# Placing a kernel's products and projections at other steps of an eight-step unit, and moving three evictions from VectorE to ScalarE and GpSimd

**Profiler page.** The page is one execution under the profiler, slowest core; times in us unless marked ns, Lnnn a source line. Parts: engine busy times, 40 slices in busy tenths (PEclk is TensorE's granted clock), DMA queues, the critical chain, the costliest instruction groups (busy, mean ns, idle before and its releaser), DMA issues.

```text
span 434.5 us, 7584 instructions
## 1 busy us (share of the span) xinstructions
PE 389.1 (90%) x2472; PEld 119.7 (28%) x2472; DVE 359.3 (83%) x639; ACT 320.0 (74%) x630; POOL 227.6 (52%) x363
## 2 busy tenths in 40 slices
PE   5739999999899999999899999999999989988973
PEld 4312122222323223322223232322232222222213
DVE  2447899999898998999798999899899989999114
ACT  1220078888788888888788888888888888988960
POOL 4662566457645765566656765476556534400200
PEclk9965579999999999999999999999999999999995
DMA  8250132014520452125311451045211541111021
GB/s 237 48 122 14 39 81 85 30 35 124 124 71 19 115 162 69 39 78 142 101 55 59 124 143 55 15 125 152 69 41 52 143 119 35 54 51 58 30 71 44
DMA packets 38204, 35.07 MB, mean 81 GB/s; under 512 B 10420, under 2 KB 31156, under 8 KB 37940
## 3 DMA queue, kind: packets, MB, share of 16 engines
q1 hardware_dynamic: 37300, 33.79, 27.8%
q10 hardware_dynamic: 864, 0.79, 0.9%
HBM read 9.53 MB, written 10.48 MB: 46 GB/s over the span
## 4 chain that ended last, share of the span: by engine, by line
PE 50%; DVE 23%; issue 7%; DMA 7%; SPq 7%; ACT 3%; POOL 2%; POOLq 0%; ACTq 0%
PE ps_pv L565 18%; DVE neg_max L835 17%; PE ps_max L545 11%; PE ps_exp L556 9%; SPq L281 6%; DMA den<-pv_spill 5%; PE ps_exp L499 4%; DVE qk L812 2%; ACT probs L712 2%; PE ps_exp L514 2%; DVE turned L798 1%; PE ps_exp L467 1%; SPq L339 1%; PE ps_max L473 1%; DVE rden_c L819 1%
## 5 line engine op out<-in xcount | busy, mean ns | idle before, releaser
L835 DVE TENSOR_REDUCE neg_max<-ps_max 128x1 f32<-128x512 f32 x512 | 319.3, 682 | 25.6 <-PE ps_max L545 23.4
L712 ACT ACTIVATE probs<-ps_exp 128x512 f32<-128x512 f32 x512 | 275.1, 607 | 48.4 <-PE ps_exp L556 47.9
L545 PE MATMUL ps_max<-k_stack,q_stack 64*128 64x512 bf16 x512 | 170.0, 399 | 21.1 <-DVE neg_max L835 16.5
L556 PE MATMUL ps_exp<-q_stack,k_stack 64*128 64x512 bf16 x512 | 161.4, 386 | 0.5 <-ACT probs L712 0.2
L565 PE MATMUL ps_pv<-probs,vals 128*32 128x512 f32 x1024 | 136.7, 606 | 1.0 <-ACT probs L712 0.6
L556 PEld LDWEIGHTS ps_exp<-q_stack,k_stack 64*128 64x128 bf16 x512 | 36.1, 93 | 139.2 <-ACT probs L712 103.7
L545 PEld LDWEIGHTS ps_max<-k_stack,q_stack 64*128 64x128 bf16 x512 | 36.3, 94 | 71.6 <-DVE neg_max L835 63.7
L1021 POOL TENSOR_TENSOR attnT<-num,rden 128x512 f32<-128x512 f32 x7 | 8.9, 1266 | 40.6 <-DMA rden<-rden_spill 40.6
L565 PEld LDWEIGHTS ps_pv<-probs,vals 128*32 128x32 f32 x1024 | 20.2, 108 | 35.5 <-issue 21.2
L939 POOL TENSOR_TENSOR max_cols<-neg_max,zeros 128x16 bf16<-128x16 f32 x32 | 7.0, 219 | 41.9 <-DVE neg_max L835 41.9
L819 DVE RECIPROCAL rden_c<-den 128x64 f32<-128x64 f32 (+1 forms) x8 | 4.4, 551 | 25.1 <-DMA den<-pv_spill 25.1
(11 more groups left out here) (110 smaller groups left out, 346.5 us busy)
## 6 DMA issues: line engine op xcount, KB each, us to landing
pv_spill<-pv SPq DMA_DIRECT2D x31, 256.0 KB, 2.1
k_stack<-parts SPq DMA_DIRECT2D x48, 128.0 KB, 2.5
q_stack<-parts SPq DMA_DIRECT2D x42, 128.0 KB, 2.5
x_in<-x_dram SPq DMA_DIRECT2D x8, 256.0 KB, 2.9
out_dram<-y SPq DMA_DIRECT2D x8, 256.0 KB, 2.4
num<-pv_spill SPq DMA_DIRECT2D x7, 256.0 KB
rden<-rden_spill SPq DMA_DIRECT2D x7, 256.0 KB
q_stack<-zeros_dram SPq DMA_DIRECT2D x10, 128.0 KB, 3.5
```

What stands on the lines that cost most here:

```text
L545: mm(dve_bank("scores", m, g)[:, :], q_stack[b % 2][at, pair, qt * P:(qt + 1) * P], k_stack[b % 2][at, pair, :], start=True, stop=True).th ...
L556: mm(act_bank("exp", t, g)[:, :], k_stack[b % 2][at, pair, kt * P:(kt + 1) * P], q_stack[b % 2][at, pair, :], start=True, stop=True).then_ ...
L712: activation(probs[:, t % STEPS, g, :], act_bank("exp", t, g)[:, :], ACT.Exp, scale=SCALE).then_inc(act_taken, 1)
L835: vec.tensor_reduce(neg_max[unit % 2][:, g, c // T, c % T:c % T + 1], dve_bank("scores", m, g)[:, :], AX_X, ALU.max, negate=True).then_inc ...
```

**Starting point.**

| | before |
|---|---|
| median of 3 runs | 437.46 us (437.44 to 438.44) |
| profiled execution, its own time | 436.28 us |
| its span | 434.5 us |
| TensorE busy | 389.1 us (90%) |
| VectorE busy | 359.3 us (83%) |
| ScalarE busy | 320.0 us (74%) |
| GpSimd busy | 227.6 us (52%) |
| granted clock, mean of the run | 0.95 |

**Task.**

```python
xn = ln(x)                                  # x: (8, 512, 128)
cq, ckv = xn @ Wd_q, xn @ Wd_kv             # 128 -> 64
query = cq @ Wu_q + rope(cq @ Wq_r)         # 16 heads of 8
key   = ckv @ Wu_k + rope(xn @ Wk_r)
value = ckv @ Wu_v
attn  = softmax(query @ key.T / 12)         # 8 x 16 x 512 x 512, by head
a = (attn @ value) @ Wo
xr, xk = mu_r*xn + (1-mu_r)*shift(xn), mu_k*xn + (1-mu_k)*shift(xn)
f = sigmoid(xr @ W_r.T) * (relu(xk @ W_k.T)**2 @ W_v.T)
out = x + a + f
```

**Change tried.** The four products of a unit stand at its steps 3, 6, 7 and 9 instead of 3, 5, 7 and 9 (9 is step 1 of the next unit). In steps 5 and 6 of a unit, the product and the projections are issued between the two score tiles for the maxima, and ScalarE takes the projections between the two exponentials. The table `AT` has other steps, `FIRST_AT` gives batch 0 its own for some jobs, and the transposition of the maxima is one step earlier. For batches 1 to 7 the turned rows, the keys and the queries go to ScalarE's banks; ScalarE adds the bias, and GpSimd multiplies by the cosines or adds the rotated rows, each in an operation of its own. Keys and queries of batch 0 stay on VectorE. The diff, cut; `keys` and `queries` change as `turn` does, and the body of `projections(t)` on TensorE and on ScalarE issues each job that is due at t, in the order of `PROJECTIONS`.

```diff
-FIRST = -28
+FIRST = -33
...
-    "load_x": -68, "stats": -59, "aggregate": -58, "rstd": -58, "xn": -56, "xT": -52, "turn": -46, "swap": -45,
-    "sum": -42, "rot": -41, "k": -38, "split_k": -37, "rest_k": -35, "q": -34, "split_q": -33, "rest_q": -31,
-    "stack": -31, "zero": -25, "mix_r": -28, "vals": -26, "ffn_r": -22, "mix_k": -21, "ffn_k": -16, "square": -15,
-    "residual": -13, "ffn_v": -10, "base": -6,
-    "gated": -9, "gather": 38, "invert": 41, "spread": 44, "normalise": 47, "out": 56, "sum_y": 57, "store": 58,
+    "load_x": -72, "stats": -64, "aggregate": -62, "rstd": -60, "xn": -58, "xT": -51, "mix_r": -48, "turn": -46,
+    "trig": -45, "mix_k": -44, "swap": -43, "sum": -40, "rot": -39, "k": -35, "split_k": -34,
+    "rest_k": -32, "q": -32, "split_q": -30, "vals": -30, "rest_q": -28, "stack": -28, "ffn_r": -22, "residual": -20, "zero": -20,
+    "ffn_k": -16, "square": -14, "ffn_v": -11, "gated": -10, "base": -6,
+    "gather": 38, "invert": 41, "spread": 44, "normalise": 47, "out": 56, "sum_y": 58, "store": 59,
 }
+
+FIRST_AT = {"residual": -16, "square": -14, "ffn_v": 5, "gated": 6, "base": 8,
+            "gather": 38, "invert": 41, "spread": 44, "normalise": 47, "out": 56, "sum_y": 58, "store": 59}
 STACK_ORDER = (0, 1, 4, 2, 3, 5)
 TAIL_AT = {"gather": 28, "invert": 30}
 
 
 def due(job, t):
 
+    if FIRST_AT.get(job) == t:
+        return 0
     n, off = divmod(t - AT[job], SPB)
-    first = 0 if AT[job] >= -LEAD else 1
-    return n if off == 0 and first <= n < B else None
+    return n if off == 0 and 1 <= n < B else None
+
+
+
+
+PRODUCT_AT = (3, 6, 7, 9)
+MIDDLE = (5, 6)
...
+def product(t):
+
+    for kt, at in enumerate(PRODUCT_AT):
+        unit = unit_before(t, at)
+        if unit is not None:
+            return unit, kt
+    return None
...
-ACT_JOBS = ("xT", "vals", "ffn_r", "ffn_k", "ffn_v", "out")
-DVE_JOBS = ("turn", "k", "q")
+PROJECTIONS = ("xT", "turn", "k", "q", "vals", "ffn_r", "ffn_k", "ffn_v", "out")
...
+        jobs = [(job, due(job, t)) for job in PROJECTIONS if due(job, t) is not None]
+        middle = t % STEPS in MIDDLE
         if t >= 0:
-            for g in range(2):
-                act["exp", t, g] = len(act)
-        unit = unit_before(t, -4)
+            act["exp", t, 0] = len(act)
+        for job in jobs if middle else ():
+            act[job] = len(act)
...
+            act["exp", t, 1] = len(act)
+        unit = unit_before(t, -5)
         if unit is not None:
             act["max", unit] = len(act)
-        for job in ACT_JOBS:
-            n = due(job, t)
-            if n is not None:
-                act[job, n] = len(act)
+        for job in () if middle else jobs:
+            act[job] = len(act)
         if 0 <= t + LEAD < ALL:
             for g in (1, 0):
                 dve["scores", t + LEAD, g] = len(dve)
-        for job in DVE_JOBS:
-            n = due(job, t)
-            if n is not None:
-                dve[job, n] = len(dve)
...
+                sp.wait_ge(turned_ready, n)
...
+                act_free("turn", n)
+                mm(act_bank("turn", n)[:, :], folded[:, F_TURN, :], xT[:, 1:1 + S],
+                   start=True, stop=True).then_inc(act_ready, 1)
...
             def step(t):
                 m = t + LEAD if 0 <= t + LEAD < ALL else None
+                middle = t % STEPS in MIDDLE
                 if t >= 0:
                     scores_for_exp(t, 0)
                 if m is not None:
-                    scores_for_max(m)
+                    scores_for_max(m, 1)
+                if middle:
+                    if product(t) is not None:
+                        probs_values(*product(t))
+                    projections(t)
+                if m is not None:
+                    scores_for_max(m, 0)
                 if t >= 0:
                     scores_for_exp(t, 1)
-                if t > STEPS and t % STEPS == 1:
-                    probs_values(t // STEPS - 1, T - 1)
-                elif t > 1 and t % 2 == 1:
-                    probs_values(t // STEPS, (t % STEPS - 3) // 2)
+                unit = unit_before(t, -5)
                 if unit is not None:
                     transpose_max(unit)
...
+                if not middle:
+                    if product(t) is not None:
+                        probs_values(*product(t))
+                    projections(t)
...
+            def take_turn(n):
+                filled("turn", n)
+                if n > 1:
+                    act.wait_ge(rotated_ready, n - 1)
+                activation(turned[:, :], act_bank("turn", n)[:, :], ACT.Identity,
+                           bias=b_fold[:, TURN:TURN + 1]).then_inc(act_taken, 1)
+
+            def take_keys_queries(name, n):
+                filled(name, n)
+                i, bias = (0, BIAS_K) if name == "k" else (1, BIAS_Q)
+                act.wait_ge(rest_ready, 2 * n - 1 + i)
+                activation(qk[:, i, :], act_bank(name, n)[:, :], ACT.Identity,
+                           bias=b_fold[:, bias:bias + 1]).then_inc(act_taken, 1)
...
+                middle = t % STEPS in MIDDLE
                 unit = unit_before(t, STEPS + 2)
                 if unit is not None:
                     take_pv(unit)
                 if t >= 0:
-                    softmax_exp(t)
-                unit = unit_before(t, -4)
+                    softmax_exp(t, 0)
+                if middle:
+                    projections(t)
+                if t >= 0:
+                    softmax_exp(t, 1)
+                unit = unit_before(t, -5)
                 if unit is not None:
                     take_max(unit)
...
+                if not middle:
+                    projections(t)
...
-            def take_rotated(name, n):
-                filled(name, n)
-                i, bias = (0, BIAS_K) if name == "k" else (1, BIAS_Q)
-                dve.wait_ge(rot_landed, 2 * DMA * n)
-                dve.wait_ge(rest_ready, 2 * n - 1 + i)
-                vec.scalar_tensor_tensor(qk[:, i, :], dve_bank(name, n)[:, :], b_fold[:, bias:bias + 1],
-                                         rot[:, i, :], ALU.add, ALU.add).then_inc(dve_taken, 1)
...
+            def turn_rows(n):
+                pool.wait_ge(act_taken, ACT_TURN["turn", n] + 1)
+                gp.tensor_tensor(turned[:, :], turned[:, :], trig[:, :], ALU.mult).then_inc(turned_ready, 1)
...
-                pool.wait_ge(dve_taken, DVE_TURN["kq"[name], n] + 1)
+                pool.wait_ge(act_taken, ACT_TURN["kq"[name], n] + 1)
+                pool.wait_ge(rot_landed, 2 * DMA * n)
+                gp.tensor_tensor(qk[:, name, :], qk[:, name, :], rot[:, name, :], ALU.add).then_inc(summed_ready, 1)
+                pool.wait_ge(summed_ready, 2 * (n - 1) + name + 1)
```

More of the change, by code:

```diff
@@ L230, in build @@
         swap_landed = sem("swap_landed")
+        turned_ready = sem("turned_ready")
         rotated_ready = sem("rotated_ready")
@@ L233, in build @@
         rot_cleared = sem("rot_cleared")
+        summed_ready = sem("summed_ready")
         part1_ready = sem("part1_ready")
@@ L296, in swap @@
             def swap(n):
-                sp.wait_ge(dve_taken, DVE_TURN["turn", n] + 1)
+                sp.wait_ge(turned_ready, n)
                 if n == 1:
@@ L310, in spread_rotated @@
                 else:
-                    sp.wait_ge(dve_taken, DVE_TURN["q", n - 1] + 1)
+                    sp.wait_ge(summed_ready, 2 * (n - 1))
                 for i in range(2):
@@ L471, in turn, with first_turn @@
                 pe.wait_ge(act_taken, ACT_TURN["xT", n] + 1)
-                dve_free("turn", n)
-                mm(dve_bank("turn", n)[:, :], folded[:, F_TURN, :], xT[:, 1:1 + S],
-                   start=True, stop=True).then_inc(dve_ready, 1)
+                act_free("turn", n)
+                mm(act_bank("turn", n)[:, :], folded[:, F_TURN, :], xT[:, 1:1 + S],
+                   start=True, stop=True).then_inc(act_ready, 1)
             def keys(n):
-                dve_free("k", n)
-                mm(dve_bank("k", n)[:, :], folded[:, F_K, :], xT[:, 1:1 + S],
-                   start=True, stop=True).then_inc(dve_ready, 1)
+                act_free("k", n)
+                mm(act_bank("k", n)[:, :], folded[:, F_K, :], xT[:, 1:1 + S],
+                   start=True, stop=True).then_inc(act_ready, 1)
             def queries(n):
-                dve_free("q", n)
-                mm(dve_bank("q", n)[:, :], folded[:, F_Q, :], xT[:, 1:1 + S],
+                act_free("q", n)
+                mm(act_bank("q", n)[:, :], folded[:, F_Q, :], xT[:, 1:1 + S],
+                   start=True, stop=True).then_inc(act_ready, 1)
+            def first_turn():
+                pe.wait_ge(act_taken, ACT_TURN["xT", 0] + 1)
+                dve_free("turn", 0)
+                mm(dve_bank("turn", 0)[:, :], folded[:, F_TURN, :], xT[:, 1:1 + S],
                    start=True, stop=True).then_inc(dve_ready, 1)
@@ L531, in out_projection, with scores_for_max @@
```

(95 more changed lines are left out.)

**After the run.** The kernel now needs 2.5% less time.

| kernel | median, us | runs | ratio to before (95% interval) |
|---|---|---|---|
| before, measured beside it | 437.45 (437.19 to 438.44) | 4 | |
| after | 426.28 (425.38 to 428.14) | 4 | 0.9746 (0.9706 to 0.9786) |

A forecast was written before the change was run, and what follows sets the result against it. TensorE and VectorE were taken to bound the kernel in turns, with only TensorE's stops shortening the end. About 8 us from stops and some 2 us from the start made 437.5 less 10, 427.5 us, range 418 to 436.5.

The forecast's parts named there:

- What bounds the kernel: Steady part: TensorE and VectorE bound in turns, busy 46.92 and 45.45 of 50 us; VectorE limits steps without product or projection.
- What TensorE's work is: Whole kernel: the change removes no TensorE work; only TensorE's stop, 9.2 of 200 us, shortens the end.
- The size of the gain in the steady part: Over the 330 us in which maxima are made: half to two thirds of about 15 us of stops back, about 8 us.
- The three reasons: Steady part: lighter VectorE, projections split 2, 2, 3, 2, and maxima overlapping a product in steps 5 and 6; about 8 us together.
- The start: Half-clock start: work of batch 0 moved out of it saves some 2 us.
- The costs on the other engines: 21 evictions: VectorE loses 15.8 us, ScalarE gains 12.6 at about 0.60 each; GpSimd gains 27 us from products and sums.
- The strongest way to a slower kernel: Every batch: `mix_r` before splitting the maxima stops TensorE, ScalarE delays exponentials; 1.5 us a batch, about 446 us; slower 0.11.

The follow-up runs named there:

- the middle place alone: The kernel before with only products issued between the two score tiles for the maxima, at the old steps, evictions still on VectorE: 436.14 us, ratio 0.9954.

**Why the prediction was right.**

The kernel went from 437.45 to 426.28 us; 427.5 was forecast, within 418 to 436.5. The main cause of the measured outcome is that TensorE stops less for a free VectorE bank behind the light steps of a unit (those without a product or projection): with a product or projection issued between the two score tiles for the maxima it does useful work there, and the three full banks keep VectorE supplied meanwhile. With nothing between them, and all else of the change kept, the kernel took 434.86 us, 8.6 us more, and TensorE's stop before those tiles, in 200 us of the steady part, was 11.4 us instead of 5.8 (9.2 before the change). To pay in full it needs VectorE's three evictions a batch (21 in all) moved to ScalarE and GpSimd: with them back on VectorE and all else kept, the kernel took 431.4 us, 5.1 us more.

**What bounds the kernel.** The prediction said that TensorE and VectorE bound it in turns: TensorE in steps with a product or projection, VectorE in light steps, where TensorE stops for want of a bank. The runs bear it out, and sharpen it. With the evictions moved off VectorE and nothing else, the kernel took 438.93 us, no faster than before (ratio 1.0028, 0.9996 to 1.006), and all 7 us of busy time taken off VectorE in 200 us came back as its idle time, 10.4 to 17.5 us. So in the steps where the evictions stood VectorE was not the limit.

**What TensorE's work is.** The prediction took it as unchanged, and counted only the stops. There are 2472 matmuls in both kernels. In the stretch from the first exponential to the last maximum, 8.2 us shorter, TensorE's idle time fell by 5.9 us (19.8 to 13.9) and its busy time by 2.3 us (328.1 to 325.8). The second part was not forecast. The busy time is a union, and pairs of score tiles in the two halves of the array overlap, so it can fall with equal work; that this is the reason here was not tested. Five batches of equal work at full clock, from ScalarE's copy of the maxima of the ninth unit to that of the 29th, show the same: 232.8 us before and 225.8 us after, of which TensorE's idle time is 12.4 and 7.8 us and its busy time 220.5 and 218.0 us.

**The size of the gain in the steady part.** Half to two thirds of 15 us of stops, about 8 us, was forecast, and 8.2 us were measured in that stretch. The agreement is in part luck. In the 200 us from 125 us the stops fell from 9.2 to 5.8 us, 37%, and in the whole stretch TensorE's idle time fell by 5.9 of 19.8 us: less than half came back. The term was met because the busy time, which was taken as unchanged, fell too. The three reasons that it gave (a lighter VectorE, an even spread of projections, work between the maxima) were put side by side without prices, as if each would pay by itself. This is where it was loose:

| kernel | us | against before | five batches of equal work, us |
|---|---|---|---|
| before | 437.45 | | 232.8 |
| evictions moved, nothing else | 438.93 | none resolved | 233.4 |
| products between the maxima at the old steps, evictions still on VectorE | 436.14 | -0.8 (-2.0 by the ratio) | 233.7, of which some 1.7 by an estimate for 3.5 us at half clock |
| both of these, at the old steps | 431.62 | -5.3 | 229.3 |
| new steps and the middle place, evictions still on VectorE | 431.4 | -5.9 | 232.0 |
| new steps and evictions moved, nothing between the maxima | 434.86 | -2.4 | 233.0 |
| the full change | 426.28 | -11.2 | 225.8 |

The times are medians, each set against the kernel before as measured beside it (436.9 to 437.45 us); the last column is of the one profiled execution of each, over the twenty units named above.

The middle place and the relief (the evictions moved) need each other. The likely reason is that TensorE can only skip a stop if VectorE then takes the tiles fast enough, and a faster VectorE only helps if tiles come. Together, at the old steps, they give 5.3 us, where the relief alone gives nothing and the middle place alone 0.8 to 2 us. With the evictions still on VectorE and products between the maxima, TensorE's stop before the score tiles fell to 6.8 us in 200, but its whole idle time was 9.3 us, as before, since it also stopped 1.4 us before a projection that goes through VectorE's three banks. The relief does two things: it takes work off VectorE, 12.6 us over 21 evictions, and it takes 21 tiles out of the three banks that the score tiles use. No run separates the two.

The full change adds 5.3 us more (431.62 to 426.28), 2.8 of them in the start. The new steps by themselves, with neither of the others, were not tried. With the new steps and the middle place but no relief, the 5.9 us don't appear in the five batches of the profiled execution (232.0 against 232.8 us), so where they lie beyond the start stays open.

**The start.** 2 us were forecast from work of batch 0 moved out of the start, where the granted clock is 0.50 (1.2 of 2.4 GHz). The stretch from the first maximum to the first exponential is 3.3 us shorter, and the kernels show by what: 23.3 to 23.8 us in the four with the old steps, 20.4 to 20.9 in the three with all the new ones, whether VectorE was relieved or not. The stretch ahead of it was 1.4 us longer, so the first exponential starts 1.9 us earlier; that first stretch also varies from 30.9 to 32.7 us between kernels. Putting one projection of batch 0 back ahead of the first exponential made it 21.9 us, so that projection is 1.4 us of it. But that kernel took 426.82 us, not resolved from 426.28, since its next stretch was shorter by 1.6 us in the profile. So the term is seen in the place that was named, and not shown in the total.

**The costs on the other engines.** VectorE was to lose 15.8 us and lost 12.6: a take lasts 0.75 us, but starts before the one ahead of it has ended. ScalarE was to take each at 0.60 us and took 0.687, with a bias column, against 0.597 for a plain copy; its busy time rose by 9.9 us instead of 12.6. GpSimd was to gain 27 us and gained 25.1. Nothing in the traces shows that these moved the end: ScalarE, at 45.15 of 50 us busy, still waits for TensorE (13.4 of its 15.0 us idle before the exponentials in 200 us), and only 0.8 us of TensorE's stops in 200 us are put down to ScalarE.

**The strongest way to a slower kernel** was that the mixing, now on GpSimd between normalising and splitting the maxima, delays the transposition of the maxima, at 1.5 us a batch, to about 446 us. That sum was wrong: eight batches at 1.5 us are 12 us, 449.5 us. The mechanism is there: the splitting starts 3.92 us after the normalising product instead of 1.53. It costs 1.8 us in four waits over 200 us, at most 0.5 us a batch, where the list of the kernel before has no such wait.

The Trainium skill, Perfetto Trace Analysis, under Optimization Strategy, says that where the most contended engine changes over time, interleaving those regimes may help in addition to optimizing within each. The traces here agree, at the scale of single steps: the products and projections put between the score tiles are worth 8.6 us, and VectorE's work made lighter alone nothing. The same section says that consistent bubbles can mean that there isn't enough SBUF or PSUM for the next tile. The kernel after still has 16 stops for VectorE in 200 us, 5.0 us in all, at three banks for VectorE, which agrees; a fourth bank was not tried.

**What to carry to other kernels.**

When two engines limit a pipeline in turns, taking work off one of them can be worth nothing until the order on the other lets it use the freed time; try both together before either is dropped as useless. Look in the timeline for the place where the in-order engine stops for a free buffer, and issue the next independent long piece there, between two requests for that buffer, rather than behind both. If an engine's idle time grows by what it was relieved of, it wasn't the limit in those steps.

**What the runs showed that was not expected.**

The two parts are far from additive: with the evictions moved the same order of products was worth 7.3 us (438.93 to 431.62), and without it 0.8 us (436.9 to 436.14; 2.0 by the ratio).

The executions of one kernel differ by 0.5 to 1.8%. In some kernels the time follows the mean granted clock of the run, in others not. The kernel with the middle place alone took 431.98 us at a mean of 0.954 and 436.89 us at 0.944; the one with batch 0's projection put back took 424.57 us at 0.956 and 428.62 us at 0.945; but of 19 executions of the kernel before the one with the highest clock, 0.957, took 438.32 us, and one at 0.946 took 437.61. The window from 75 to 125 us has a mean clock of 0.97 in the kernel with the evictions alone, with TensorE busy 45.76 of the 50 us, and 1.00 in the kernel after, with 47.18, so part of that stretch in the first ran at half clock.

In the kernel after, VectorE still reaches the reciprocal before the gathered sums have landed, and waits there 3.7 us in four batches. In one of them it sat idle for 1.24 us, and TensorE then stopped 0.79 us at the next score tile. The timeline of VectorE and then of TensorE:

```profile
205.83 0.55 DVE L873 RECIPROCAL rden_c<-den 128x64 f32<-128x64 f32 x1 [1.24 <-DMA den<-pv_spill]
```

```profile
206.98 0.39 PE L569 MATMUL ps_max<-k_stack,q_stack 64*128 64x512 bf16 x1 [0.79 <-ACT probs L759]
```

The profile names ScalarE for that stop; but the first reduction behind the reciprocal ran from 206.30 to about 206.92 us, and the tile's matmul starts at 206.98 us, so it was more likely the bank that this reduction held.
